# A graph kernel on eight cores: ten more slots of store, an earlier copy of the own products, a new order of loads

**Profiler page.** How to read it: one execution, slowest core, us unless ns; L and a number is a source line. 1 busy time by engine, 2 the same in 40 slices (tenths; PEclk the granted TensorE clock), 3 DMA queues, 4 the chain that set the end, 5 groups by cost and what they waited for, 6 DMA issues and landing times.

```text
span 371.5 us, 4678 instructions; the slowest of 8 cores (365.7 to 371.5 us)
## 1 busy us (share of the span) xinstructions
PE 324.0 (87%) x1192; PEld 201.4 (54%) x1192; DVE 237.4 (64%) x356; ACT 156.4 (42%) x359; POOL 12.5 (3%) x20
## 2 busy tenths in 40 slices
PE   4990983969499988986999998999988999999996
PEld 2880531634367665554566465747644576556642
DVE  0389758687888688286996189958214857743330
ACT  3333030303032032103030885353999997999200
POOL 1000000000000000000000000000500212000000
PEclk9997697999789999996999999999999999999999
DMA  6999999999999997989917966879970210000000
GB/s 175 336 321 348 331 339 340 337 336 342 330 337 330 341 337 226 292 304 324 337 54 219 371 183 256 281 251 337 293 283 1 56 56 30 1 3 0 0 2 28
DMA packets 20649, 84.19 MB, mean 227 GB/s; under 512 B 2192, under 2 KB 2704, under 8 KB 14608
## 3 DMA queue, kind: packets, MB, share of 16 engines
q1 hardware_dynamic: 19616, 82.85, 67.1%
q10 hardware_dynamic: 1008, 1.05, 1.2%
HBM read 83.62 MB, written 0.26 MB: 226 GB/s over the span
## 4 chain that ended last, share of the span: by engine, by line
PE 39%; DMA 29%; ACT 11%; DVE 10%; issue 7%; SPq 2%; DVEq 0%; ACTq 0%
DMA store<-adj_cells 29%; PE bank L498 14%; PE bank L503 11%; PE bank L572 6%; PE bank L517 3%; DVE row_part L764 2%; ACT store L655 2%; ACT store L646 2%; DVE own_sum L840 2%; ACT store L649 2%; PE bank L563 1%; DVE row_part L774 1%; SPq L415 1%; PE bank L480 1%; DVE store L852 1%
## 5 line engine op out<-in xcount | busy, mean ns | idle before, releaser
L498 PE MATMUL bank<-store,support 128*128 128x512 f32 x252 | 120.7, 620 | 12.3 <-DMA store<-adj_cells 10.2
L503 PE MATMUL bank<-store,support 128*128 128x256 f32 x392 | 95.2, 395 | 12.0 <-DMA store<-adj_cells 6.3
L503 PEld LDWEIGHTS bank<-store,support 128*128 128x128 f32 x392 | 76.3, 198 | 33.0 <-issue 23.6
L498 PEld LDWEIGHTS bank<-store,support 128*128 128x128 f32 x252 | 48.9, 199 | 66.1 <-issue 65.3
L609 ACT ACTIVATE degree<-bank 128x2 f32<-128x2 f32 (+1 forms) x15 | 2.6, 171 | 152.5 <-PE bank L480 152.5
L764 DVE TENSOR_TENSOR row_part<-row_part,store 128x1024 f32<-128x1024 f32 x37 | 45.3, 1225 | 19.7 <-DMA store<-adj_cells 17.4
L824 DVE TENSOR_TENSOR store<-store 128x1024 f32<-128x1024 f32 x16 | 20.5, 1299 | 20.6 <-ACT store L651 20.6
L517 PE MATMUL bank<-store,support 128*128 128x512 f32 x64 | 28.8, 594 | 2.6 <-ACT support L635 2.1
L572 PE MATMUL bank<-store 128*128 128x512 f32 x64 | 28.5, 592 | 0.0
L811 DVE TENSOR_TENSOR col_sum<-col_sum,store 128x1024 f32<-128x1024 f32 (+3 forms) x24 | 21.4, 892 | 2.5
L840 DVE TENSOR_TENSOR own_sum<-own_sum,store 128x512 f32<-128x512 f32 x30 | 20.7, 690 | 2.5
(11 more groups left out here) (76 smaller groups left out, 301.1 us busy)
## 6 DMA issues: line engine op xcount, KB each, us to landing
store<-adj_cells SPq DMA_DIRECT2D x40, 1024.0 KB, 18.9
store<-adj_cells SPq DMA_DIRECT2D x13, 768.0 KB, 12.7
store<-adj_cells SPq DMA_DIRECT2D x39, 256.0 KB, 10.2
store<-adj_cells SPq DMA_DIRECT2D x16, 512.0 KB, 10.0
store<-adj_own SPq DMA_DIRECT2D x8, 1024.0 KB, 7.8
store<-x_turned SPq DMA_DIRECT2D x8, 256.0 KB, 6.5
store<-x_tiles SPq DMA_DIRECT2D x5, 256.0 KB, 2.6
store<-x_tiles ACTq DMA_DIRECT2D x3, 256.0 KB, 5.4
```

Of the source, the lines that this page charges most:

```text
L498: last = pe.matmul(bank[j][:, :].rearrange("p (h w) -> p h w", w=W), support[:, k, :], cut, start=first, stop=False, skip_group_check=True)
L503: last = pe.matmul(bank[j][:, half], support[:, k, :], store[:, slot, a, :], start=first and n == 0, stop=False, skip_group_check=True)
```

**Timings so far.**

- time, median of 3 runs: 375.91 us (373.82 to 376.76)
- the profiled execution: 373.14 us, span of its slowest core 371.5 us
- PE (TensorE) busy: 324.0 us, 87%
- DVE (VectorE) busy: 237.4 us, 64%
- ACT (ScalarE) busy: 156.4 us, 42%
- moved by DMA: 84.19 MB, mean 227 GB/s
- SPq, 1 MB load of cells: 40, 18.9 us from issue to landing

**Task.**

```python
def layernorm(x):
    return (x - mean(x)) / sqrt(var(x) + 1e-5)

h = relu(layernorm(x))
a = adj + eye(n)
d = rsqrt(sum(a, axis=1))
x = x + d[:, None] * a * d[None, :] @ (h @ W0) + B0
h = relu(layernorm(x))
sens = exp(-2 * (1 / adj - 1) ** 2)
weights = where(adj < 1, sens, 0)
x = x + weights @ (h @ W1 + B1)
```

**Patch.** The store grows from 79 to 89 slots of 2 KB on each partition. The room comes from three places: the ring for DMA descriptors is set to 1 KB, the row accumulator is kept once (with a small sum for each of two steps), and the column sums are kept for 12 steps and not 14. Some small tensors share their place with others. The copy of the own products (`add_own_products`) of the steps in `ACC_EARLY` stands right behind the last row fold of the step, ahead of what is left of the columns and of the own sums. The planner's figures and the tables of the order are new.

```diff
-SLOTS = 79
+SLOTS = 89
-AGAIN = {11: 5, 12: 5, 13: 8, STEPS: STEPS, STEPS + 1: STEPS}
-OWN_LOAD = [7, 8, 9, 10, 10, 11, 12, 13]
-EDGE_TILES = {9: 6, 10: 2, 12: 6, 13: 6, 15: 2, 16: 2, 17: 2, 18: 4, 19: 2}
+AGAIN = {11: 2, 12: 1, 13: 9, STEPS: STEPS, STEPS + 1: STEPS}
+OWN_LOAD = [7, 7, 9, 10, 10, 11, 11, 13]
+EDGE_TILES = {8: 2, 9: 6, 10: 2, 11: 2, 12: 4, 13: 4, 14: 2, 17: 4, 18: 4, 19: 2}
-DEGREE_AT = [3, 3, 4, 5, 3, 4, 3, 5, 4, 5, 5, 5, 4, 4]
-OWN_AT = 1
+DEGREE_AT = [2, 3, 4, 5, 6, 4, 3, 3, 4, 5, 2, 4, 4, 4]
+OWN_AT = 0
+ACC_EARLY = (7, 9, 10, 11, 12,)
-CELL_TIME, PRODUCT_TIME, SUM_TIME, DEGREE_TIME, SCALE_TIME = 0.839, 2.0, 0.7, 1.7, 4.974
-DMA_START, PE_START, TOKENS_END = 8.0, 37.45, 21.083
-APART = 14.703
-SPREAD, AT_ONCE = 0.795, 0.024
+CELL_TIME, PRODUCT_TIME, SUM_TIME, DEGREE_TIME, SCALE_TIME = 0.839, 2.288, 0.861, 3.181, 4.524
+DMA_START, PE_START, TOKENS_END = 8.0, 40.053, 21.45
+APART = 14.301
+SPREAD, AT_ONCE = 0.869, 0.027
...
-    nc = bass.Bass("TRN2", target_bir_lowering=False)
+    nc = bass.Bass("TRN2", target_bir_lowering=False, dynamic_dma_scratch_size=1024)
...
-        col_sum = sb("col_sum", [P, STEPS * W])
-        row_part = sb("row_part", [P, 2, 2 * STEP_T, W])
+        col_sum = sb("col_sum", [P, (STEPS - 2) * W])
+        row_part = sb("row_part", [P, 2 * STEP_T, W])
+        row_sum = sb("row_sum", [P, 2, W])
...
-                if s >= 2 and load is rows[s][0]:
-                    dve.wait_ge(degree_out, s - 1)
+                if s and load is rows[s][0]:
+                    dve.wait_ge(row_folded, sum(folds(n) for n in range(s)))
...
-                    dve.tensor_tensor(both[:, 0], both[:, 0], both[:, 1], ALU.add).then_inc(row_folded, 1)
+                    if s >= 2:
+                        dve.wait_ge(degree_out, s - 1)
+                    dve.tensor_tensor(row_sum[:, s % 2], both[:, 0], both[:, 1], ALU.add).then_inc(row_folded, 1)
...
             for s in range(STEPS + 1):
-                for load in rows[s] if 0 < s < STEPS else []:
+                for load in (x for x in summable if s and (x in columns[s - 1] or s < STEPS and x in rows[s])):
+                    if load.kind == "column":
+                        add_column(load, s - 1)
+                        continue
                     sum_row(load, s)
...
-                for load in columns[s - 1] if s else []:
-                    add_column(load, s - 1)
+                    if load is rows[s][-1] and s - 1 in own_steps and s - 1 in ACC_EARLY:
+                        add_own_products(s - 1)
...
-                if s - 1 in own_steps:
+                if s - 1 in own_steps and s - 1 not in ACC_EARLY:
                     add_own_products(s - 1)
```

More of the change, by code:

```diff
@@ L56 @@
 XT0 = SLOTS - N // CELL
-AGAIN = {11: 5, 12: 5, 13: 8, STEPS: STEPS, STEPS + 1: STEPS}
-OWN_LOAD = [7, 8, 9, 10, 10, 11, 12, 13]
-EDGE_TILES = {9: 6, 10: 2, 12: 6, 13: 6, 15: 2, 16: 2, 17: 2, 18: 4, 19: 2}
+AGAIN = {11: 2, 12: 1, 13: 9, STEPS: STEPS, STEPS + 1: STEPS}
+OWN_LOAD = [7, 7, 9, 10, 10, 11, 11, 13]
+EDGE_TILES = {8: 2, 9: 6, 10: 2, 11: 2, 12: 4, 13: 4, 14: 2, 17: 4, 18: 4, 19: 2}
 EDGES_FROM = min(EDGE_TILES)
-DEGREE_AT = [3, 3, 4, 5, 3, 4, 3, 5, 4, 5, 5, 5, 4, 4]
-OWN_AT = 1
+DEGREE_AT = [2, 3, 4, 5, 6, 4, 3, 3, 4, 5, 2, 4, 4, 4]
+OWN_AT = 0
 OWN_LATE = 0
-COLUMN_FIRST = ()
 CONSTS_AT = 9
+ACC_EARLY = (7, 9, 10, 11, 12,)
 OWN_PRODUCT = [max(s + OWN_LATE, min(2 * p + 2, STEPS)) for p, s in enumerate(OWN_LOAD)]
-CELL_TIME, PRODUCT_TIME, SUM_TIME, DEGREE_TIME, SCALE_TIME = 0.839, 2.0, 0.7, 1.7, 4.974
-DMA_START, PE_START, TOKENS_END = 8.0, 37.45, 21.083
-APART = 14.703
-SPREAD, AT_ONCE = 0.795, 0.024
+CELL_TIME, PRODUCT_TIME, SUM_TIME, DEGREE_TIME, SCALE_TIME = 0.839, 2.288, 0.861, 3.181, 4.524
+DMA_START, PE_START, TOKENS_END = 8.0, 40.053, 21.45
+APART = 14.301
+SPREAD, AT_ONCE = 0.869, 0.027
 class Load:
@@ L95, in order_of_loads @@
         if s + 1 < STEPS:
-            row, column = groups("row", s + 1, s, PAIRS), groups("column", s, s + 2, STEPS)
-            loads += column + row if s in COLUMN_FIRST else row + column
+            loads += groups("row", s + 1, s, PAIRS) + groups("column", s, s + 2, STEPS)
         if s + 2 in AGAIN and s + 2 < STEPS:
@@ L301, in graph_layers @@
         bias = [sb(f"bias{n}", [P, D]) for n in range(2)]
-        var, vlog, vseed, vtmp, rstd0, rstd1, epsdeg = (
-            sb(n, [P, TILES]) for n in ("var", "vlog", "vseed", "vtmp", "rstd0", "rstd1", "epsdeg"))
+        var, vlog, vseed, vtmp, rstd0, epsdeg = (sb(n, [P, TILES]) for n in ("var", "vlog", "vseed", "vtmp", "rstd0", "epsdeg"))
         degree, dlog, dseed, dhalf, dprod, dstep, dinv, droot, scale = (
             sb(n, [P, TILES]) for n in ("degree", "dlog", "dseed", "dhalf", "dprod", "dstep", "dinv", "droot", "scale"))
+        rstd1 = rstd0
         relu = [col_sum[:, n * SLAB:(n + 1) * SLAB] for n in range(2)]
@@ L310, in graph_layers @@
         mixed = [col_sum[:, (4 + n) * SLAB:(5 + n) * SLAB] for n in range(2)]
-        mixed_own = col_sum[:, 6 * SLAB:7 * SLAB]
-        spare = row_part[:, :, :, :].rearrange("p a b c -> p (a b c)")
+        mixed_own = own_sum[:, :]
+        spare = row_part[:, :, :].rearrange("p a w -> p (a w)")
         diag = spare[:, 0:SLAB]
@@ L378, in folds, with col_part @@
             return 2 + (s >= 2)
+        def col_part(first, end):
+            return col_sum[:, (first - 2) * W:(end - 2) * W]
         own_steps = sorted(set(OWN_PRODUCT))
@@ L479, in degree_sums @@
                     k = s * STEP_T + t
-                    last = pe.matmul(bank[DEG_BANK][:, k:k + 1], row_part[:, s % 2, 0][:, tile_cols(t)], ones[:, 0:1],
+                    last = pe.matmul(bank[DEG_BANK][:, k:k + 1], row_sum[:, s % 2][:, tile_cols(t)], ones[:, 0:1],
                                      start=True, stop=True)
@@ L745, in sum_row @@
                 wait_load(dve, load)
-                if s >= 2 and load is rows[s][0]:
-                    dve.wait_ge(degree_out, s - 1)
+                if s and load is rows[s][0]:
+                    dve.wait_ge(row_folded, sum(folds(n) for n in range(s)))
                 c, count = cells_of(load), len(load.cells)
-                both = row_part[:, s % 2]
+                both = row_part[:, :]
                 half = [both[:, h * STEP_T:(h + 1) * STEP_T] for h in range(2)]
@@ L792, in sum_row @@
                         dve.wait_ge(summed, number[columns[s - 2][-1]] + 1)
-                        dve.tensor_tensor(both[:, 0], both[:, 0], col_sum[:, s * W:(s + 1) * W], ALU.add).then_inc(row_folded, 1)
+                        dve.tensor_tensor(row_sum[:, s % 2], row_sum[:, s % 2], col_part(s, s + 1), ALU.add).then_inc(row_folded, 1)
                         folded[0] += 1
@@ L802, in add_column @@
                 r = load.cells[0][0]
-                out = col_sum[:, r * W:(r + len(load.cells)) * W].rearrange("p (c w) -> p c w", w=W)
+                out = col_part(r, r + len(load.cells)).rearrange("p (c w) -> p c w", w=W)
                 if s == 0:
```

**Predicted.** The prediction took loads to bound the kernel up to about 171 us, and TensorE behind that. From 375.9 us it took 5.2 for the copy and 1 for the clock, added 0.7 for costs: 370.4 us, range 364 to 377.

**Effect.** The edit saved 2.6% of the run time.

The changed kernel takes 364.94 us in the median of 4 runs (364.49 to 365.05), against 375.51 us (373.82 to 376.76) for the kernel before. The ratio is 0.974 with a 95% interval of 0.971 to 0.978: faster by 2.6%, or 9.7 us (the two medians themselves lie 10.6 us apart).

A forecast was written before the change was run, and what follows sets the result against it.

The forecast's parts named there:

- the one term on the path: Copy of the own products: waits of 4.6 us (first copy) and 0.6 us (a later one), 5.2 us back if moved.
- the clock behind it: In 171 to 202 us, granted clock 0.92: less TensorE idle ahead returns 1 us of the 2.5 at full clock.
- The loads: Up to about 171 us loads bound the kernel, DMA engines 100 to 93% busy; at most 3 us idle fillable.
- The larger store counts for nothing.: Steps 11 to 13: six cells fewer fetched again, about 1.6 MB or 4.7 us, counted as no gain.
- The 0.6 us of a later copy: TensorE's wait for a later copy of the own products, 0.6 us, expected back within the 5.2 us.
- The 0.7 us for the single accumulator and the further own piece: Single row accumulator and one more own piece at step 7 cost VectorE and the queue 0.7 us.
- The other side: Over 28 to 171 us the 1 KB descriptor ring lowers the load rate by, say, 5%; kernel takes about 378 us.

**Why the prediction was right, and where it was not.**

**The main cause is the copy of the own products behind the row fold.** The kernel before with that move alone ran at 0.985 of its time, 1.5% or 5.6 us of the 2.6% measured for the whole change. TensorE had stood 4.6 us for this copy on the slowest core. The prediction read the wait as the one term on the path and counted 5.2 us for it and for a later copy, and 1 us for the clock behind it. The mechanism held; the two sizes were off in opposite directions. With the move alone step 8's degree came 4.1 us earlier (median of the cores) and step 9's 5.0. In the median core about 2.6 us of that were the wait (0.8 to 4.6 over the eight cores; the prediction had the longest), and about 2.7 us came as the same products ran at a granted clock of 1.00 in both steps, where it had been 0.95 in the first and 0.90 in the second; a new wait of 0.6 us went against it. That 6.2 us counted and 5.0 us measured lie so close is in part luck. Put back to its old place in the new kernel, the copy cost some 20 us, in waits of 7.3 and 10.1 us on the slowest core and a granted clock of 0.88 and 0.87 in the stretches behind them (175 to 202 and 236 to 250 us), as the new order sums two own pieces ahead of the first copy and asks for the degree of step 11 earlier.

**The loads.** The prediction took the kernel as bound by its loads up to 171 us and counted the 5.3 us of idle between 145 and 171 us to them. That reading was wrong at its end: 4.6 of the 5.3 us are the wait for the copy, and TensorE's last wait for a load on that core is 1.2 us at 131 us.

**"The larger store counts for nothing."** By itself that held, and more: with the ten slots and their memory alone the kernel took 1.010 of its time before. TensorE does not wait for loads where the six cells were saved. But this step failed for the whole change. The new tables gain only with the slots as far as was tried: planned for 79 slots they took 1.012 of the time before, 377.4 us.

**The term left out is the end.** The prediction had no term for the edge stages, the work on the own part of the matrix for layer 2, of which the new table `EDGE_TILES` moves two more tiles ahead of step 14. From the degree of step 14 to the last instruction it took 98.1 to 99.2 us on all cores with the old table and 95.9 to 96.1 with the new one, whatever else was changed. ScalarE has 4.7 us less to do there and TensorE's idle time falls from 7.8 to 4.9 us. The edge table alone does it: added to the kernel before with the moved copy it gave 96.0 us, and taken out of the kernel after 98.2. The chain that ended last went 11% through ScalarE before, 2% after; before it read

```profile
PE 39%; DMA 29%; ACT 11%; DVE 10%; issue 7%; SPq 2%; DVEq 0%; ACTq 0%
```

The place of this 2.2 us was there to be seen: that chain ran through ScalarE's edge lines, among others, from 272 to 330 us, but the prediction's windows stop at 202 us.

**What the new edge table costs in the middle** is why the rest needs the whole change. With the copy, the new edge table and 79 slots the kernel took 0.996 of the time before: steps 11 to 14 grew by 7.5 us against the copy alone, as the queue stood still for slots and cells came late. With 89 slots and the other tables as before it was 1.002. With all the tables it was 0.974. Step 14's degree came at 265.0 us with the copy moved alone and at 265.4 with the whole change: up to there the slots and the other tables bring nothing of their own in the median core, they keep the middle as short while the edge stages move forward, and what the whole change has beyond the copy is the end. So the second part of the gain, about 1.1%, belongs to slots and tables together, and can't be shared out between them. Which of the other tables does it (the cells fetched again, the own loads, the places of the degree sums, the planner's figures) was not tried.

**What stays open.** The planner reads the number of slots, the cells fetched again and the first step of the edge table, so every run in which one of these was changed without the rest got a plan of loads of its own. All five of them lost in the middle: step 14's degree came 4.0 us later than before with the memory alone, 10.3 later than after with 79 slots in the new kernel, 10.5 later than after with the old edge table in it, and 7.1 and 6.5 us later than with the copy alone when the edge table was added with 79 or with 89 slots. Only the two runs that moved the copy alone kept the plan of their kernel. So the runs show that the plan counts, and that the tables of the new kernel fit it; they don't show that 79 slots with tables made for them would lose, nor how much of a loss is the slots and how much a plan that no table was fitted to.

**The sizes.** Predicted were 370.4 us, a gain of 5.5 us, within 364 to 377; measured were 364.9, at the lower end of that range and with nearly twice the gain. In the median core the gain is 4.6 us up to step 14's degree and 2.2 us in the end, 6.8 us. The slowest core of the profiled executions gained 8.2 us, as it lay 3.1 us above the median core before and 1.9 us after. The median of the runs gained 9.7 us by the ratio; the profiled execution of the kernel before, 373.1 us, was one of its faster ones.

**Small terms.** The 0.6 us of a later copy did not come back: in the new order a copy ends a wait of 2.6 us, at step 11, right behind a row fold that is late itself, as VectorE had stood 4.95 us for the row's first cells. The 0.7 us for the single accumulator and the further own piece cannot be told apart, and no run shows them: the degree of step 7 came at 145.8 us before, 145.4 with the memory side alone, which has the single accumulator, and 146.4 after.

**The other side,** a 1 KB descriptor ring that slows the loads, did not come about. With the memory part alone the loads ran at 338 GB/s between 80 and 100 us on core 4, against 334 before, and at 326 against 328 over 28 to 171 us in the median of the cores. The page after has 81.27 of its 82.61 MB on a queue that it calls hardware_dynamic. The Trainium skill, "DMA: Bandwidth & Descriptors", section "SWDGE vs HWDGE vs iDMA", says that the ring in on-chip memory holds descriptors which GpSimd writes for its own transfers, and that transfers of SyncE and ScalarE, whose descriptors hardware makes, never touch it. By that rule the ring's memory was unused here and could be given to the store; the trace agrees so far as the rate of the loads, 326 GB/s against 328, did not fall with the ring.

**What to carry to other kernels.**

Where two engines share a buffer, look at the order in which the one that must release it does its work: a short copy that stood behind seven sums held TensorE for 4.6 us on the slowest core, and two moved lines won 1.5%. A wait can cost more than its length: here about as much again came back in the same two steps, where the granted clock rose from 0.95 and 0.90 to 1.00. Read the waits through to the last instruction, and not only where the diff seems to act: work moved off the engine that the final chain runs through can shorten the end, here by 2.2 us. A planned order, its buffer count and its tables belong together in these runs: parts of this change that gain together lose by themselves, so a part tried alone judges the part and not the whole.

**What the runs showed that was not expected.**

More room made the kernel slower: with ten more slots and the memory that makes room for them, all tables as before, it took 1.010 of the time. The planner cut the same cells into 103 and not 108 transfers, and in the median core the waits for two copies grew from 2.6 to 3.2 us and from nothing to 1.9. That the new plan, and not the single accumulator, is the cause was not shown. An issuing queue that stands still is not seen when it stands: with the copy moved and the new edge table, at 79 slots, the DMA engines of one core were 15% busy from 205 to 215 us while TensorE was fully busy, and TensorE's 5.1 us wait came at 230 to 235. The end of the kernel is exact, 96.0 us on all eight cores with the new edge table, while the middle differs by 6.6 us from core to core.
